# Moving the a tiles of a graph network's kernel into its last stage, with other shares of the row loads

## What was changed

- The a tiles leave the loop. TensorE multiplies them in the last stage, in the order of TAIL, into 12 slots of 256 columns in six PSUM banks (three sets of four, taken again when VectorE has read them); L1021 reads them there. One tile is made ahead of the mending, the rest behind it.
- The bias comes in through TensorE too, as a bf16 matmul of ones with the bias in three bf16 parts, which VectorE makes once in the loop.
- The tiles of x, transposed, are loaded in 15 DMAs, one a group, from two groups earlier counted from the last product; all 49 stay in place.
- SyncE loads nine row tiles at five rows a group, instead of seven at four; ScalarE seven at four, instead of five at three. GpSimd is left with 675 gathers instead of 679.
- The one-hot products are made at 2.02 tiles a group instead of 2.12, and so end some 11 groups later.

```diff
-DIRECT_GROUPS = (35, 69, 98, 130, 162, 194, 226)
+DIRECT_GROUPS = (29, 54, 81, 105, 130, 157, 182, 207, 234)
 DIRECT_SLOTS = 3
-ROWS_A_GROUP = 4
+ROWS_A_GROUP = 5
 LOADED = 32
-ACT_GROUPS = (47, 91, 133, 175, 221)
-ACT_ROWS = 3
+ACT_GROUPS = (37, 67, 101, 133, 163, 195, 227)
+ACT_ROWS = 4
 ACT_LOADED = 16
 PRODUCTS = 10
 HEAD = 10
-PACE = ((400, 2.12),)
+PACE = ((400, 2.02),)
 APART = 4
-A_ROUND = 2
...
-    A_FROM = LAST_HOT[-1] + 5
-    A_AT = {A_FROM + i: list(range(A_ROUND * i, min(A_ROUND * (i + 1), NT))) for i in range(-(-NT // A_ROUND))}
+    XT_FROM = LAST_HOT[-1] + 3
...
+    XT_AT = {XT_FROM + j: j for j in range(len(TAIL))}
+    A_PLACE = [4 * ((2 - j) % 3) for j in range(len(TAIL))]
...
-        a_sb = shared[:, 0:NT * D].rearrange("p (t d) -> p t d", d=D)
-        xt_late = shared[:, NT * D:(NT + 2 * CHUNK) * D].rearrange("p (j k n) -> p j k n", k=KC, n=P)
-        assert (NT + 2 * CHUNK) * D <= NT * D * SPLITS // 2
+        summed = shared[:, 0:NT * D].rearrange("p (t d) -> p t d", d=D)
+        xt_late = shared[:, 0:NT * D].rearrange("p (t k n) -> p t k n", k=KC, n=P)
...
+        high, middle, bias_parts, ones_b = hot[:, 0, 0:D], hot[:, 1, 0:D], hot[:, 2, 0:D], hot[:, 3, 0:P]
...
-        acc = ps("acc", [P, ROUND, D])
+        banks_6 = ps("banks_6", [P, 2 * ROUND, D])
+        acc = banks_6[:, 0:ROUND, :]
         ps_rows = ps("ps_rows", [P, 2, D])
         ps_t, ps_b = ps_rows[:, 0:1, :], ps_rows[:, 1:2, :]
-        ps_a = [ps(f"ps_a{i}", [P, 2, D]) for i in range(3)]
+        ps_a = [banks_6[:, ROUND + 2 * i:ROUND + 2 * i + 2, :] for i in range(3)]
...
-                if g == A_FROM - 2:
+                if g in XT_AT:
+                    t, n, _ = TAIL[XT_AT[g]]
                     sp.wait_ge(s_hotused, PRODUCTS * NT)
-                    for t in range(2 * CHUNK):
-                        load_tile(t)
+                    sp.dma_start(summed[:, t:t + n, :],
+                                 xt[t:t + n].rearrange("t p k n -> p t (k n)")).then_inc(s_at[XT_AT[g]], 16)
...
-                for t in A_AT.get(g, []):
-                    pe.wait_ge(s_at[t % (2 * CHUNK)], 16 * (t // (2 * CHUNK) + 1))
-                    if t == 0:
-                        pe.wait_ge(s_far, 2 * PRODUCTS)
-                    if t >= 2:
-                        pe.wait_ge(s_aev, t - 1)
+
+            def a_tiles(j):
+                t0, n, _ = TAIL[j]
+                pe.wait_ge(s_at[j], 16)
+                if j >= 3:
+                    pe.wait_ge(s_taken, j - 2)
+                for i in range(n):
+                    to = banks_6[:, A_PLACE[j] + i, :]
+                    pe.matmul(to, ones_b, bias_parts, start=True, stop=False)
                     for k in range(KC):
-                        mm = pe.matmul(ps_a[t % 2][:, 0, :], xt_late[:, t % (2 * CHUNK), k, :], theta_sb[:, k, :],
-                                       start=(k == 0), stop=(k == KC - 1))
+                        mm = pe.matmul(to, xt_late[:, t0 + i, k, :], theta_sb[:, k, :], start=False, stop=(k == KC - 1))
                     mm.then_inc(s_amm, 1)
 
+            pe.wait_ge(s_parts, 8)
+            pe.wait_ge(s_far, 2 * PRODUCTS)
+            a_tiles(0)
...
+            pe.wait_ge(s_copied, COPIED // 2)
+            for j in range(1, len(TAIL)):
+                a_tiles(j)
...
+                if g == XT_FROM:
+                    dve.wait_ge(s_hotused, PRODUCTS * NT)
+                    nc.vector.memset(ones_b, 1.0).then_inc(s_parts, 1)
+                    nc.vector.memset(bias_parts, 0.0).then_inc(s_parts, 1)
+                    nc.vector.tensor_copy(high, bias[:]).then_inc(s_parts, 1)
+                    dve.wait_ge(s_parts, 3)
+                    nc.vector.tensor_copy(bias_parts[0:1, :], high[0:1, :]).then_inc(s_parts, 1)
+                    nc.vector.scalar_tensor_tensor(bias[:], high, -1.0, bias[:], ALU.mult, ALU.add).then_inc(s_parts, 1)
+                    dve.wait_ge(s_parts, 5)
+                    nc.vector.tensor_copy(middle, bias[:]).then_inc(s_parts, 1)
+                    dve.wait_ge(s_parts, 6)
+                    nc.vector.tensor_copy(bias_parts[32:33, :], middle[32:33, :]).then_inc(s_parts, 1)
+                    nc.vector.scalar_tensor_tensor(bias_parts[64:65, :], middle[64:65, :], -1.0, bias[64:65, :], ALU.mult,
+                                                   ALU.add).then_inc(s_parts, 1)
...
-                for t in A_AT.get(g, []):
-                    dve.wait_ge(s_amm, t + 1)
-                    nc.vector.scalar_tensor_tensor(a_sb[:, t, :], ps_a[t % 2][:, 0, :], 1.0, bias[:], ALU.mult,
-                                                   ALU.add).then_inc(s_aev, 1)
...
-            dve.wait_ge(s_aev, NT)
...
-                y, z = a_sb[:, t:t + n, :], hist[:, slot:slot + n, :]
+                y, z = summed[:, t:t + n, :], hist[:, slot:slot + n, :]
                 dve.wait_ge(s_max[j], 16 * n)
-                nc.vector.scalar_tensor_tensor(y, rows[:, slot:slot + n, :], 1.0, y, ALU.mult,
+                dve.wait_ge(s_amm, NORMALISED[j])
+                nc.vector.scalar_tensor_tensor(y, rows[:, slot:slot + n, :], 1.0,
+                                               banks_6[:, A_PLACE[j]:A_PLACE[j] + n, :], ALU.mult,
```

More of the change, by code:

```diff
@@ L129, in build @@
     assert (NT - 1) % X_TILES == 0 and EMPTIED < NG and max(X_AT) < NG
-    assert ENDS_AT < NG and max(A_AT) < NG and max(CONVERTED_AT) < LATE and max(SIGN_AT) < EDGES_AT
+    assert ENDS_AT < NG and max(CONVERTED_AT) < LATE and max(SIGN_AT) < EDGES_AT
     GATHERED = [k for k in range(STEPS) if k not in EARLY_OF and k not in PRODUCT_OF and k not in DIRECT_OF
@@ L151, in build @@
                              default=None))
+    XT_AT = {XT_FROM + j: j for j in range(len(TAIL))}
+    A_PLACE = [4 * ((2 - j) % 3) for j in range(len(TAIL))]
+    assert max(XT_AT) < NG
     NORMALISED = [sum(n for _, n, _ in TAIL[:j + 1]) for j in range(len(TAIL))]
@@ L190, in build @@
         hot = work[:, 4 * D:4 * D + HOT * AT_ONCE * P // 2].bitcast(BF16).rearrange("p (i e) -> p i e", i=HOT)
-        assert KC * AT_ONCE * P <= 4 * D
+        high, middle, bias_parts, ones_b = hot[:, 0, 0:D], hot[:, 1, 0:D], hot[:, 2, 0:D], hot[:, 3, 0:P]
+        assert KC * AT_ONCE * P <= 4 * D and D <= AT_ONCE * P and HOT >= 4
         batch = sb("batch", [P, AT_ONCE * (D + 2 * P)])
@@ L330, in build @@
         s_ends = sem("last_edges_ready")
-        s_at = [sem(f"xt_tile_loaded{i}") for i in range(2 * CHUNK)]
+        s_parts = sem("bias_parts_made")
+        s_at = [sem(f"xt_tiles_loaded{j}") for j in range(len(TAIL))]
         s_amm = sem("a_tile_in_psum")
-        s_aev = sem("a_tile_evacuated")
         s_pad = sem("short_tile_cleared")
@@ L364, in _ @@
             xt_flat = xt_sb.rearrange("p j k n -> p j (k n)")
-            late_flat = xt_late.rearrange("p j k n -> p j (k n)")
             table = b_table.rearrange("(c j p) d -> c p j d", j=CHUNK, p=P)
@@ L418, in _ @@
             by_load = x[0:(NT - 1) * P].rearrange("(c t p) d -> c p t d", p=P, t=X_TILES)
[L420 to L424, removed]
             for g in range(NG):
@@ L447, in _ @@
                     sp.dma_start(x_sb[:, i * X_TILES:(i + 1) * X_TILES, :], by_load[i]).then_inc(s_x, 16)
[L448 to L451, removed]
             out_tiles = out[0:(NT - 1) * P].rearrange("(t p) d -> p t d", p=P)
```

## What the kernel has to compute

```python
x_src = x[src]
x_dst = x[dst]
theta_x = (x_dst - x_src) @ theta_w.T + theta_b
phi_x = x_src @ phi_w.T + phi_b
e = jax.nn.relu(theta_x + phi_x)
out = jax.ops.segment_max(e, dst, num_segments=x.shape[0])
out = jnp.where(jnp.isfinite(out), out, 0.0)
x = _layernorm(x + out, axis=-1)
```

## The kernel as it stood

| | before |
|---|---|
| time, median of 3 runs | 1013.12 us (1012.63 to 1013.68) |
| time of the profiled execution | 1012.63 us |
| its span | 1010.8 us |
| PE busy | 826.3 us (82%) |
| VectorE busy | 697.0 us (69%) |
| ScalarE busy | 421.8 us (42%) |
| GpSimd busy | 749.9 us (74%) |
| gathers of L488 | 679, 646.8 us busy |

### Profiler output for the unedited kernel

One profiled execution on the slowest core, in us unless ns is written; L12 is line 12 of the kernel. 1 busy time (PEld: TensorE's weight loads), 2 busy tenths in 40 slices (PEclk: granted clock), 3 DMA queues, 4 the chain that ended last, 5 costly groups with the idle time before them and its releaser, 6 DMA issues.

```text
span 1010.8 us, 18165 instructions
## 1 busy us (share of the span) xinstructions
PE 826.3 (82%) x3806; PEld 438.1 (43%) x3875; DVE 697.0 (69%) x1805; ACT 421.8 (42%) x935; POOL 749.9 (74%) x788
## 2 busy tenths in 40 slices
PE   5968899999999999999999999999998946650000
PEld 5834444455455554454455445544543424440000
DVE  6756666767777767676767667768676546666798
ACT  3842344444444444344444354444332232221466
POOL 7777777777777777777777777777777777775773
PEclk9979999999999999999999999999999979985555
DMA  8965676687768777768777877777867789875465
GB/s 269 377 219 184 226 231 228 213 285 240 255 224 262 240 251 245 251 223 261 243 250 235 263 230 253 244 244 242 267 216 234 243 273 305 287 247 184 125 207 176
DMA packets 117748, 243.95 MB, mean 241 GB/s; under 512 B 20241, under 2 KB 58982, under 8 KB 117638
## 3 DMA queue, kind: packets, MB, share of 16 engines
q1 hardware_dynamic: 78244, 138.69, 38.0%
q0 software_dynamic: 37488, 102.39, 35.3%
q10 hardware_dynamic: 1906, 1.72, 0.7%
HBM read 127.30 MB, written 115.45 MB: 240 GB/s over the span
## 4 chain that ended last, share of the span: by engine, by line
PE 29%; POOL 27%; DMA 15%; issue 13%; DVE 12%; ACT 2%; ACTq 1%; SPq 0%; DVEq 0%; POOLq 0%
PE ps_a L683 25%; POOL rows L488 25%; DMA rows<-b_table,idx 11%; DVE acc L917 5%; DMA b_table<-rows 2%; PE ps_rows L707 2%; POOL rows L514 2%; DVE work L865 1%; DVE shared L1024 1%; DVE shared L1021 1%; DVE stats L1038 1%; PE ps_d L719 1%; ACT hist L590 1%; ACT rows L542 1%; ACTq L569 1%
## 5 line engine op out<-in xcount | busy, mean ns | idle before, releaser
L488 POOL DMA_INDIRECT rows<-b_table,idx x679 | 646.8, 953 | 207.0 <-issue 182.9
L683 PE MATMUL ps_a<-work,shared 128*128 128x512 bf16 x2871 | 654.2, 381 | 26.5 <-DVE work L865 22.9
L917 DVE SCALAR_TENSOR_TENSOR acc<-acc,reset,rows 128x256 f32<-128x256 f32 x674 | 331.6, 492 | 249.1 <-DMA rows<-b_table,idx 195.7
L683 PEld LDWEIGHTS ps_a<-work,shared 128*128 128x128 bf16 x2940 | 285.7, 98 | 365.2 <-DVE work L865 28.1
L590 ACT COPY hist<-acc 128x512 f32<-128x512 f32 x389 | 221.9, 591 | 231.3 <-DVE acc L917 228.9
L865 DVE TENSOR_SCALAR work<-batch,node 128x512 bf16<-128x512 int16 x490 | 159.7, 369 | 5.6 <-PE ps_a L683 5.6
L745 PE MATMUL ps_a<-theta_sb,shared 128*128 128x256 f32 x196 | 56.2, 440 | 37.8 <-DVE shared L973 30.9
L598 ACT ACTIVATE ps_d<-ps_d,part_up 128x391 f32<-128x391 f32 x98 | 55.2, 563 | 73.4 <-issue 70.5
L474 POOL DMA_INDIRECT early<-in_x,idx_first x51 | 51.6, 1012 | 17.1 <-issue 14.9
L745 PEld LDWEIGHTS ps_a<-theta_sb,shared 128*128 128x128 f32 x196 | 40.9, 219 | 53.1 <-issue 39.8
L514 POOL DMA_INDIRECT rows<-runmax,end_row x49 | 48.2, 983 | 16.3 <-issue 14.6
(11 more groups left out here) (133 smaller groups left out, 441.4 us busy)
## 6 DMA issues: line engine op xcount, KB each, us to landing
runmax<-hist SPq DMA_DIRECT2D x260, 384.0 KB
direct<-b_table SPq DMA_DIRECT2D x896, 1.0 KB
rows<-b_table,idx POOLq DMA_INDIRECT x679, 3.8
b_table<-rows SPq DMA_DIRECT2D x7, 896.0 KB, 8.5
shared<-in_xt SPq DMA_DIRECT2D x49, 128.0 KB, 4.3
early<-in_x SPq DMA_DIRECT2D x12, 512.0 KB
out<-hist SPq DMA_DIRECT2D x11, 512.0 KB, 3.3
late_max<-b_table ACTq DMA_DIRECT2D x256, 1.0 KB
```

The costliest lines, as they stand in the source:

```text
L488: pool.indirect_dma_start(out=rows[:, PLACE[k], :], out_offset=None, in_=b_table, in_offset=bass.IndirectOffsetOnAxis(ap=idx[:, k:k + 1], ...
L683: mm = pe.matmul(ps_a[banks(b)[k]][:].rearrange("p j d -> p (j d)"), split[:, part, t, k * P:(k + 1) * P], hot[:, i % HOT, :], start=(t == ...
L917: nc.vector.scalar_tensor_tensor(new, former, reset[:, k:k + 1], row_at(k), ALU.min, ALU.max).then_inc(s_fold, 1)
```

## Expected

GpSimd's gathers were taken to bound the loop, with TensorE only just not the limit. Fewer gathers, shorter TensorE waits, ScalarE jitter and the PSUM add gave 1013.1 - 5.0 - 1.5 + 1 + 1 = 1008.6 us, range 1003 to 1018.

## Measured

Run time stayed within half a per cent, down by 0.17%.

| | before | after |
|---|---|---|
| time, median of 28 runs each | 1012.31 us (1010.72 to 1015.16) | 1010.65 us (1008.46 to 1012.41) |
| ratio after / before | | 0.9983, 95% interval 0.9977 to 0.9989 |
| time of the profiled execution | 1012.63 us | 1012.63 us |
| its span | 1010.8 us | 1010.8 us |
| gathers of the loop, first start to last start | 70.9 to 923.4 us | 71.0 to 919.3 us |

The change is 0.17% faster, some 1.7 us. The profiled execution of after lies 2 us above its median and has the same span as the one of before, so the two traces show what was won in one place and given back in another; the sizes are taken from the medians and from the experiments.

The account below looks back on a forecast made before the run.

Parts of the forecast that it names:

- GpSimd sets the pace, 1.257 us a gather, four fewer are 5.0 us: In the loop, GpSimd's gathers set the time at 1.257 us a row tile; four fewer save 5.0 us.
- 1.5 us more for waits on TensorE that shrink: In the loop, relieving TensorE, taken as only just not the limit, shortens waits on it and saves 1.5 us.
- ScalarE's fourth row a group costs 1 us of jitter: In the loop, a fourth row load adds ScalarE 0.4 us a group, fitting its idle time with 1 us of jitter.
- The last stage costs 1 us, because the sum reads PSUM: In the last stage, VectorE's add reading PSUM may take 0.07 us longer, 1 us in all; TensorE keeps ahead.
- The way to the other side: In the last stage, TensorE's clock stays at half, four tiles take 9 us against 5.2: about 1035 us; any slowdown got 0.19.

## Afterwards

### Why the prediction was right in its direction, and where its sum was wrong

The main cause first. The change is two changes of opposite sign. One moves four row tiles from GpSimd's gathers to loads by SyncE and ScalarE, the other moves the a tiles (the target nodes' part of the linear step) from the loop into the last stage. GpSimd's gathers set the pace of the loop, and four fewer of them give 5 us: with the row shares changed alone the kernel ran at 0.9946 of the time before, 5.5 us faster by that ratio and 5.0 us by the medians. The a tiles' move gives 3 us back, because more gathers of the last stage are held up by VectorE instructions with two inputs in SBUF: with the a tiles moved alone it ran at 1.0031, 3.1 us slower, and with the move kept but no such large instruction left in the last stage it ran at 0.9950, level with the shares alone. The two parts sum to 1.9 us by the medians and 2.4 us by the ratios, and the change measured 1.7 us (1012.31 to 1010.65 us, ratio 0.9983, 0.9977 to 0.9989).

- **"GpSimd sets the pace, 1.257 us a gather, four fewer are 5.0 us": right.** The gathers' starts stand 1.259 us apart after the change and 1.257 us before it, though TensorE's busy time in the middle of the loop fell from 198.6 to 191.1 us in 200. In the profiled executions the last gather of the loop starts 4.1 us earlier, and 3.1 us earlier with the shares alone, less than 5.0 us in both; the time with the shares alone fell by 5.5 us (4.1 to 7.0).
- **"1.5 us more for waits on TensorE that shrink": wrong, it was nothing that can be seen.** The prediction gave no row for this size. With the pace of the products put back from 2.02 to 2.12 a group, and all else as in the change but for three row loads that stand one or two groups later, TensorE was busy for 198.5 of 200 us again, and the ratio was 0.9976 (0.9963 to 0.9988) against 0.9983. An engine at 99% was not the limit: with either pace GpSimd's gathers stood 1.256 to 1.259 us apart.
- **"ScalarE's fourth row a group costs 1 us of jitter": not seen.** With four rows a group and the pace and the a tiles as before, the gain was 5.0 us by the medians, all that four gathers are worth; its interval of 4.1 to 7.0 us doesn't shut out a cost of up to 0.9 us.
- **"The last stage costs 1 us, because the sum reads PSUM": the size and the reason were wrong, and this is the step that failed.** The sum takes 1.19 to 1.24 us from SBUF and 1.19 to 1.22 us from PSUM; the 0.07 us more that the prediction took for PSUM had no row behind it. In this stage GpSimd and VectorE are nearly level: four gathers that nothing holds up take 5.0 us, and a step without waits takes VectorE 5.17 us. But VectorE's ten steps between the first and the last full set of four tiles took 56.04 instead of 52.98 us, mainly because the gathers they wait for were held up: VectorE waited for them 3.74 us instead of 1.32 us. A gather that starts while VectorE is in a 128x1024 float32 instruction with two inputs in SBUF takes 0.95 us plus what is left of that instruction, less 0.13 us: 1.77 us where 0.96 us were left, 1.95 us where 1.14 us were left. One that starts inside the sum with an input in PSUM takes 0.94 us. The Trainium skill has this in SBUF — State Buffer, section "Who interferes with whom": "A DVE instruction with two SBUF inputs contends with a GpSimd instruction that reads SBUF". The trace agrees, as far as its sizes go; that the gathers' index columns in SBUF are what GpSimd reads is argued and not shown. The 0.13 us comes from the trace.
- **Why the move made more such meetings.** Before, sum, guard and relu all had two inputs in SBUF and followed each other closely. A gather held up by the sum was let go at its end, and the following ones then started in the last quarter of a microsecond of a VectorE instruction, where they were longer by at most 0.11 us; only one was held up by more, 0.58 us. After, the sum no longer holds the gathers, so the next one starts a little way into the guard, waits for what is left of it, and its landing, as the last of its four, starts a later sum of VectorE, with much the same places on the next round: the long gathers start 0.42, 0.27, 0.50, 0.09 and 0.74 us into five guards in a row. That the order of starts is the reason is read off these two traces; no run shifted the starts alone. That the held up gathers are the cost is shown: with sum and guard in PSUM, and so no such instruction in the last stage, all 49 gathers took 0.94 to 0.98 us, the ten steps took 52.98 us, and the ratio was 0.9950, 3.3 us better than the change and like the row shares alone (0.9946).
- **The way to the other side, a clock at half in the last stage with some 1035 us: it did not come.** Up to 923.5 us TensorE had been idle for 61 us, and the clock stood at half (1.2 GHz). A tile took 1.92 us then, from 925.5 to 929.5 us, and 1.03 us from then on. The granted clock was 1.00 from 940 to 960 us and 0.93 from 960 to 985 us. It fell back to half twice, at about 981 and 991 us, just after TensorE had waited 2.40 and 2.89 us for VectorE. This cost nothing that shows: the four tiles that VectorE added at 984.37 us had been multiplied from 968.4 to 972.5 us, before the clock fell. The prediction's sizes were too high here as well. Four tiles with their bias take 3.9 us at full clock and 7.7 us at half (starts 0.975 and 1.93 us apart), where it had 4.5 and 9 us, and its own terms, eight steps of 9 - 5.2 us on top of 1008.6 us, add up to 1039 us and not 1035.

These are TensorE's lines after it had been idle, at first, four microseconds later, and when the clock had fallen again (a float32 tile is four matmuls):

```profile
925.68 1.92 PE L740 MATMUL banks<-theta_sb,shared 128*128 128x256 f32 x4
...
929.53 1.06 PE L740 MATMUL banks<-theta_sb,shared 128*128 128x256 f32 x4
...
982.04 1.92 PE L740 MATMUL banks<-theta_sb,shared 128*128 128x256 f32 x4
```

The time of 1010.65 us lay in the range, and on the side that was forecast, but the gain was 1.7 us where 4.5 us were forecast (1013.1 to 1008.6 us): the terms of 1.5 us for TensorE and of 1 us for the last stage were off by 1.5 and 2 us, both too hopeful, and the 1 us for ScalarE was not seen. With these put right the sum is 5.0 - 3.1 = 1.9 us of gain. The direction was kept because the loss, three times the size that was forecast and by a mechanism that was not foreseen, stayed below the gain; that much was luck.

What stays open is up to 1 us between the loop and the last stage, and the remaining 0.6 of the 3.06 us in the ten steps, which are not waits for gathers. From the last gather of the loop to the first of the last stage it took 10.6 us before and with the row shares alone, and 10.8 to 11.6 us in the four kernels with the a tiles moved. In the changed kernel GpSimd waited there for 6.6 us for the last running maxima to be written, where before it had waited 5.6 us for VectorE, with the DMA engines 94% busy from 880 to 920 us, against 73% before; whether the later loads of x are behind it wasn't tried.

### What to carry to other kernels

Of two engines that both look like the limit, ask the one whose starts stand at a fixed distance: here GpSimd at 1.26 us a gather, though TensorE was 99% busy, and only taking gathers off GpSimd paid. When GpSimd generates gathers beside VectorE, count VectorE's long instructions with two inputs in SBUF and give them an input in PSUM where one is free; and when a change takes away one such instruction of a row of them, look at what the next gathers meet. Test the parts of a change singly: a small net gain hid a gain of 5 us and a loss of 3 us.

### What the runs showed of the hardware that was not expected

- GpSimd's indirect DMA of 128 rows is held up by a running VectorE scalar_tensor_tensor of 128x1024 float32 with two SBUF inputs (1.77 and 1.95 us instead of 0.95), and not by one with a PSUM and an SBUF input (0.94 and 0.95 us, one of them started 0.10 us into it). With the guard as a tensor_scalar on PSUM and relu with one input there, all 49 gathers took 0.94 to 0.98 us.
- VectorE's 128x1024 float32 sum takes as long from PSUM and SBUF (1.19 to 1.22 us) as from SBUF alone (1.19 to 1.24 us).
